# Token choice and expert MLPs in one block, with plain scatters into one cleared array per expert

### What is the reference?

```python
def _L1_ffn_ref(x, Wr, W1, b1, W2, b2):        # B*S = 4096 tokens, D = 128, E = 8
    k = max(4, ceil(N * 2.0 / E))              # 1024 tokens for each expert
    xt = x.reshape(N, D)
    scores = softmax(xt @ Wr, axis=-1)
    G, idx = top_k(scores.T, k)                # [8, 1024]
    X_in = xt[idx]
    h = gelu(einsum('ekd,edh->ekh', X_in, W1) + b1[:, None, :], approximate=False)   # hidden 512
    X_e = einsum('ekh,ehd->ekd', h, W2) + b2[:, None, :]
    contrib = (G[..., None] * X_e).reshape(E * k, D)
    out = zeros((N, D)).at[idx.reshape(-1)].add(contrib)

x = x + 0.5 * _L0_ffn_ref(_layernorm(x), ...)
x = x + _L0_attn_ref(_layernorm(x), ...)
x = x + 0.5 * _L0_ffn_ref(_layernorm(x), ...)
x = x + 0.5 * _L1_ffn_ref(_layernorm(x), ...)      # "ffn0"
x = x + _L1_attn_ref(_layernorm(x), ...)
x = x + 0.5 * _L1_ffn_ref(_layernorm(x), ...)      # "ffn1", the last layer
```

### What was edited?

Choice and experts become one stage. The search step forms its next candidates in one operation, and its loop is unrolled. Chosen tokens are ranked once, over those above and those equal to the threshold together. Slots are sorted expert by expert, with one-hot columns of 64 in place of 128, and only token numbers are sorted: the gates are stored beside the normed rows and come with the gather. The gathers of the first three experts are issued as soon as their numbers are there, while TensorE's expert work waits for all eight. Each expert has an array of its own of 4096 rows in DRAM, which is cleared first; its rows go there by plain scatters, without addition; the whole array is then loaded and added to x by VectorE. x is no longer stored before the experts.

```diff
-def choose_tokens(nc, C, name, logits, cap, slot_id, slot_gate):
...
+def token_experts(nc, C, name, logits, x, xn_rows, sums, W1, b1col, W2, bias_at, out=None):
...
+            @block.sync
+            def _(sp):
+                def weights(e):
+                    u = e % 2
+                    sp.dma_start(w1[:, u, :], W1[e, :, :]).then_inc(s_w[u], 16)
+                    sp.dma_start(w2[:, u, :, :], W2[e, :, :].rearrange("(c f) d -> f c d", f=P)).then_inc(s_w[u], 16)
+                for e in range(2):
+                    weights(e)
+                sp.wait_ge(s_gate, 1)
+                sp.dma_start(xn_rows[:, D:ROW].rearrange("(t p) e -> p t e", p=P), gate[:, :, :]).then_inc(s_gates, 16)
+                sp.wait_ge(s_zero, 1)
+                for e in range(E):
+                    sp.dma_start(sums[e].rearrange("(p a n) d -> p a (n d)", p=P, n=8), spread(zero[:, :], nt // 8, 1))\
+                        .then_inc(s_clear[e], 16)
+                def load(e):
+                    u = e % 2
+                    rows = sums[e].rearrange("(t p) d -> p t d", p=P)
+                    sp.wait_ge(s_sc[e], HI * 16)
+                    for k in range(4):
+                        if e >= 2:
+                            sp.wait_ge(s_added, (e - 2) * 4 + k + 1)
+                        part = slice(k * nt // 4, (k + 1) * nt // 4)
+                        sp.dma_start(got[:, u, part, :], rows[:, part, :]).then_inc(s_in[u][k], 16)
+                for e in range(E):
+                    if e + 2 < E:
+                        sp.wait_ge(s_y, 2 * e + 2)
+                        weights(e + 2)
+                    load(e)
+                if out is not None:
+                    rows = out.rearrange("(t p) d -> p t d", p=P)
+                    for k in range(4):
+                        part = slice(k * nt // 4, (k + 1) * nt // 4)
+                        sp.wait_ge(s_added, (E - 1) * 4 + k + 1)
+                        sp.dma_start(rows[:, part, :], x[:, part, :]).then_inc(s_back, 16)
+                    sp.wait_ge(s_back, 64)
...
+                def gather(e):
+                    pool.wait_ge(s_ids, e + 1)
+                    for k in range(HI):
+                        pool.indirect_dma_start(
+                            xg[:, e % G, k, :], None, xn_rows,
+                            bass.IndirectOffsetOnAxis(ap=ids[:, e, k:k + 1], axis=0)).then_inc(s_g[e % G][k // 4], 16)
+                def scatter(e):
+                    pool.wait_ge(s_clear[e], 16)
+                    for k in range(HI):
+                        if k % 4 == 0:
+                            pool.wait_ge(s_yev, 2 * e + k // 4 + 1)
+                        pool.indirect_dma_start(
+                            sums[e], bass.IndirectOffsetOnAxis(ap=ids[:, e, k:k + 1], axis=0),
+                            y[:, e % 2, k, :], None).then_inc(s_sc[e], 16)
+                pool.wait_ge(s_gates, 16)
+                for e in range(G):
+                    gather(e)
+                for e in range(E):
+                    scatter(e)
+                    if e + G < E:
+                        gather(e + G)
...
             @block.tensor
...
+                for e in range(E):
+                    pe.wait_ge(s_fields, e // 2 + 1)
+                    pe.wait_ge(s_hot, e + 1)
+                    if e >= 2:
+                        pe.wait_ge(s_ids, e - 1)
+                    for t in range(nt):
+                        for v in range(2):
+                            mm = pe.matmul(p_got[e % 2][LO * v:LO * v + LO, :, :], hot_lo[:, e % 2, t, :],
+                                           fields[:, e // 2 % 2, :, v:16:2, (e % 2) * nt + t],
+                                           start=(t == 0), stop=False, skip_group_check=True)
...
+                pe.wait_ge(s_ids, E)
+                transposes(0)
+                for n in range(UNITS):
+                    first(n)
+                    if n + 1 < UNITS:
+                        transposes(n + 1)
+                    if n:
+                        second(n - 1)
+                second(UNITS - 1)
...
             @block.vector
...
+                for n in range(DIGITS):
+                    tried = cand[:, n % 2, :] if n else C["digit_i"][:, 0, :]
+                    with nc.allow_low_precision("counts up to 256"):
+                        for d in range(3):
+                            dve.tensor_scalar(hit[:, d, :], score_T[:, :], tried[:, d + 1:d + 2].bitcast(F32), 0.0,
+                                              ALU.is_ge, ALU.add, accum_out=cnt[:, d:d + 1]).then_inc(s_cnt, 1)
+                    dve.wait_ge(s_sum, n + 1)
+                    step(dve.scalar_tensor_tensor(kept[:, :], p_sum, float(cap), C["digit"][:, n, 1:4],
+                                                  ALU.is_ge, ALU.mult))
+                    step(dve.tensor_reduce(add[:, :], kept[:, :], AXX, ALU.max))
+                    step(dve.scalar_tensor_tensor(cand[:, (n + 1) % 2, :], C["digit_i"][:, n + 1, :], tried[:, 0:1],
+                                                  add[:, :].broadcast_to([P, 4]), ALU.bitwise_or, ALU.bitwise_or))
...
+                def columns(j):
+                    if j >= 2:
+                        dve.wait_ge(s_pick, 2 * j - 2)
+                    own = hi_bf[:, 2 * j:2 * j + 2, :].rearrange(flat)
+                    step(dve.tensor_tensor(hot[:, :, :], spread(own, 16, 1), hi_no[:, :, :], ALU.is_equal))
+                    step(dve.tensor_scalar(fields[:, j % 2, 0, :, :], hot[:, :, :], pcol[:, 0:1], None, ALU.mult))
+                    step(dve.tensor_tensor(fields[:, j % 2, 1, :, :], hot[:, :, :], spread(tile_no[:, :], 16, 1), ALU.mult))
+                    dve.sem_inc(s_fields, 1)
+                def expert_ids(e):
+                    dve.wait_ge(s_pick, e + 1)
+                    step(dve.tensor_copy(pick[:, :, :], p_got[e % 2]))
+                    dve.scalar_tensor_tensor(ids[:, e, :], pick[:, 1, :], float(P), pick[:, 0, :], ALU.mult, ALU.add)\
+                       .then_inc(s_ids, 1)
+                    dve.wait_ge(s_ids, e + 1)
+                for e in range(E):
+                    if e % 2 == 0:
+                        columns(e // 2)
+                    dve.wait_ge(s_wide, e + 1)
+                    if e >= 2:
+                        dve.wait_ge(s_pick, e - 1)
+                    dve.tensor_tensor(hot_lo[:, e % 2, :, :], spread(lo_no[:, :], nt, 1), lo_wide[:, e % 2, :, :],
+                                      ALU.is_equal).then_inc(s_hot, 1)
+                    if e:
+                        expert_ids(e - 1)
+                expert_ids(E - 1)
+                def keep(n):
+                    dve.wait_ge(s_tp, n + 1)
+                    if n >= 2:
+                        dve.wait_ge(s_h, (n - 1) * NL)
+                    dve.tensor_copy(xgT[:, n % 2, :], ps[:, n % 2, :]).then_inc(s_tev, 1)
+                def scale(n):
+                    e, g = n // 2, n % 2
+                    dve.wait_ge(s_y, n + 1)
+                    if e >= 2:
+                        dve.wait_ge(s_sc[e - 2], HI * 16)
+                    dve.tensor_tensor(y[:, e % 2, 4 * g:4 * g + 4, :],
+                                      ps[:, 2 + g, :].rearrange("p (k d) -> p k d", k=4),
+                                      xg[:, e % G, 4 * g:4 * g + 4, D + e:D + e + 1].broadcast_to([P, 4, D]), ALU.mult)\
+                       .then_inc(s_yev, 1)
+                def add_sums(e, k):
+                    part = slice(k * nt // 4, (k + 1) * nt // 4)
+                    dve.wait_ge(s_in[e % 2][k], (e // 2 + 1) * 16)
+                    if e:
+                        dve.wait_ge(s_added, (e - 1) * 4 + k + 1)
+                    dve.tensor_tensor(x[:, part, :], x[:, part, :], got[:, e % 2, part, :], ALU.add).then_inc(s_added, 1)
+                keep(0)
+                for n in range(UNITS):
+                    if n + 1 < UNITS:
+                        keep(n + 1)
+                    if n:
+                        scale(n - 1)
+                        back = n - 6
+                        if back >= 0:
+                            for k in range(2):
+                                add_sums(back // 2, 2 * (back % 2) + k)
+                scale(UNITS - 1)
+                for back in range(UNITS - 6, UNITS):
+                    for k in range(2):
+                        add_sums(back // 2, 2 * (back % 2) + k)
...
-        xn_rows = nc.dram_tensor("xn_rows", [nt * P, D], F32, kind="Internal").ap()
-        acc_rows = nc.dram_tensor("acc_rows", [nt * P, D], F32, kind="Internal").ap()
+        xn_rows = nc.dram_tensor("xn_rows", [nt * P, D + 8], F32, kind="Internal").ap()
+        sums = [nc.dram_tensor(f"sums{e}", [nt * P, D], F32, kind="Internal").ap() for e in range(8)]
...
-                norm_stage(nc, C, name + "n", x, router=wr[:, :], logits=logits, norm_to_dram=xn_rows,
-                           x_to_dram=acc_rows, loads=[(b1col[:, :, :], a["c_fb1"])])
```

(154 more changed lines are left out.)

360 lines of the change are left out of this document (55 added, 305 removed).

### What did one profiled run look like?

One profiled execution on the slowest core, in us unless ns is written; L12 is line 12 of the kernel. 1 busy time (PEld: TensorE's weight loads), 2 busy tenths in 40 slices (PEclk: granted clock), 3 DMA queues, 4 the chain that ended last, 5 costly groups with the idle time before them and its releaser, 6 DMA issues. The chain is left out here.

```text
span 1999.5 us, 45280 instructions
## 1 busy us (share of the span) xinstructions
PE 1391.1 (70%) x14672; PEld 796.1 (40%) x14672; DVE 1012.5 (51%) x2593; ACT 808.4 (40%) x1401; POOL 764.5 (38%) x1215
## 2 busy tenths in 40 slices
PE   2865699996893039776175899884999783059773
PEld 1333234342341025454033566543664451036442
DVE  5466577774546771110654577475882326841110
ACT  1445377775451043111163677662552421142220
POOL 3441355554260047787011122101440100337885
PEclk9988699999896559888576999877998896569887
DMA  4006322220002013333263222052540011013333
GB/s 127 11 5 223 100 71 65 65 64 13 11 0 85 0 32 65 62 61 32 57 211 117 78 90 93 15 190 97 161 139 0 11 36 49 0 45 62 60 62 67
DMA packets 147373, 136.64 MB, mean 68 GB/s; under 512 B 17191, under 2 KB 134572, under 8 KB 147246
## 3 DMA queue, kind: packets, MB, share of 16 engines
q1 hardware_dynamic: 124750, 118.67, 18.8%
q0 software_dynamic: 22528, 16.79, 6.3%
HBM read 75.89 MB, written 60.82 MB: 68 GB/s over the span
## 5 line engine op out<-in xcount | busy, mean ns | idle before, releaser
L1640 DVE TENSOR_REDUCE attw_minus_max<-attw_banks 128x2 f32<-128x640 f32 (+1 forms) x192 | 178.5, 955 | 66.6 <-PE attw_banks L1415 61.9
L1617 ACT ACTIVATE attw_weights<-attw_banks 128x768 f32<-128x768 f32 (+1 forms) x192 | 165.0, 880 | 60.2 <-PE attw_banks L1449 57.6
L1640 DVE TENSOR_REDUCE two_minus_max<-two_banks 128x4 f32<-128x768 f32 x128 | 119.1, 953 | 77.5 <-PE two_banks L1415 77.4
L1378 POOL TENSOR_SCALAR_AFFINE_SELECT attw_weights<-attw_weights 128x512 f32<-128x512 f32 x192 | 117.6, 637 | 96.9 <-ACT attw_weights L1617 96.2
L1617 ACT ACTIVATE two_weights<-two_banks 128x768 f32<-128x768 f32 (+1 forms) x128 | 114.4, 918 | 42.7 <-PE two_banks L1415 42.2
L868 POOL DMA_INDIRECT acc_rows<-ffn1m_y,ffn1m_ids_added x64 | 100.4, 1569 | 22.0 <-issue 19.1
L868 POOL DMA_INDIRECT acc_rows<-ffn0m_y,ffn0m_ids_added x64 | 100.1, 1564 | 22.1 <-issue 19.4
L1430 PE MATMUL attw_banks<-attw_k_rows,attw_q_rows 64*64 64x320 bf16 (+1 forms) x1024 | 71.3, 313 | 39.1 <-DMA attw_k_rows<-k_stack 27.8
L963 ACT ACTIVATE ffn1m_hidden<-ffn1m_banks,ffn1m_b 128x512 f32<-128x512 f32 x64 | 41.7, 689 | 132.1 <-POOL ffn1m_b L858 106.0
L963 ACT ACTIVATE ffn0m_hidden<-ffn0m_banks,ffn0m_b 128x512 f32<-128x512 f32 x64 | 41.5, 689 | 132.2 <-POOL ffn0m_b L858 106.1
L925 PE MATMUL ffn1m_banks<-ffn1m_xgT,ffn1m_w 128*128 128x512 f32 x128 | 72.1, 715 | 32.2 <-ACT ffn1m_hidden L963 30.5
(11 more groups left out here) (532 smaller groups left out, 3305.8 us busy)
## 6 DMA issues: line engine op xcount, KB each, us to landing
attw_q_rows<-q_stack SPq DMA_DIRECT2D x32, 256.0 KB, 2.8
attw_k_rows<-k_stack SPq DMA_DIRECT2D x32, 256.0 KB, 3.0
two_q_rows<-q_stack SPq DMA_DIRECT2D x32, 256.0 KB, 2.8
two_k_rows<-k_stack SPq DMA_DIRECT2D x32, 256.0 KB, 3.0
two_q_rows<-q_stack SPq DMA_DIRECT2D x64, 128.0 KB, 2.7
two_k_rows<-k_stack SPq DMA_DIRECT2D x64, 128.0 KB, 2.8
q_stack<-two_parts SPq DMA_DIRECT2D x16, 384.0 KB, 2.8
k_stack<-two_parts SPq DMA_DIRECT2D x16, 384.0 KB, 3.1
```

The lines of the kernel that those rows point to most:

```text
L1378: ins = pool.affine_select(out=o, in_=o, compare_op=ALU.is_ge, fill=0.0, base=0, pattern=[[0, 4], [over_q, P]], channel_multiplier=over_k)
L1617: act.activation(pt[:, (g * U + n) % NB, :, 0:w], ps[:, 2 * pair:2 * pair + 2, 0:w], ACT.Exp, scale=SCALE).then_inc(s_exp, 1)
L1640: dve.tensor_reduce(nmax[:, g % 2, :, 4 * prl:4 * prl + 4][:, :, tiles], ps[:, 2 * pair:2 * pair + 2, 0:count * w].rearrange("p a (i w) -> ...
```

### How long did it take before?

| | |
|---|---|
| median of three executions | 1984.59 us |
| the profiled execution | 2001.15 us |
| its span | 1999.5 us |
| granted TensorE clock, mean | 0.832 |
| TensorE busy | 1391.1 us, 70% |
| VectorE busy | 1012.5 us, 51% |
| ScalarE busy | 808.4 us, 40% |
| GpSimd busy | 764.5 us, 38% |
| moved by DMA | 136.64 MB, mean 68 GB/s |

### What was expected?

GpSimd, issuing every row transfer, was taken to bound both token-expert blocks, with TensorE binding next. Per block 20 + 10 + 10 = 40 us, less 2 for additions, so 76 us in all: 1984.6 to about 1908 us, range 1860 to 1955.

### Faster or slower?

Faster: a run takes 8.0% less time than it did.

The kernel after takes 1826.78 us (median of four, 1823.5 to 1840.04) against 1987.82 us for the kernel before in the same comparison: a ratio of 0.9202, 95% interval 0.9149 to 0.9255.

A forecast was written before the change was run, and what follows sets the result against it.

The forecast's parts named there:

- about 20 were forecast for each: Choice, each block: about 10 us from early gathers and no barrier, about 10 from search step, ranking and gate fields.
- GpSimd binds the expert stages, and a plain scatter costs what a gather does: Token-expert blocks: GpSimd issues every transfer; adding scatter 1569 ns, plain one estimated at a gather's 967 ns.
- Of 38 us less GpSimd work in a block only about 20 come back, since TensorE then binds: Expert stages: 64 x 0.6 = 38 us less GpSimd work per block, 20 us of it expected back.
- The bound that was read: Experts: TensorE's idle time before the first layer's matmuls, 32.2 us, of which 20 were expected back.
- The one-hot selection gains little, since 32 comparisons took 39 us: Selection in the choice: little gain; 32 comparisons took 39 us, 256 matmuls 203 ns each.
- The feared 512 small matmuls: Selection: 512 smaller matmuls may pace it; in the unfavourable case they take 10 us longer than the old ones.
- Shorter search steps, one ranking and no gate fields give about 10 us: Choice, each block: shorter search step, single ranking and missing gate fields give about 10 us more.
- Gathers ahead and one barrier less give about 10 us: Between choice and experts: first three experts gathered during the choice, barrier gone, about 10 us per block.
- 32 MB more per block find room, and VectorE's additions cost 2 us: Clearing and loading fit, DMA share being 0.02 in choice, 0.37 among experts; additions cost 2 us per block.
- The end of the block, forecast as even: Block's end: a load, four additions and a store cost about what the shorter queue of scatters saves.
- The strongest way to the other side, about 2010 us: Plain scatters no cheaper, loads and additions delaying rows, selection matmuls 10 us longer: about 2010 us; over 0.5% slower 0.06.

### Why the direction was right and the size too small

The forecast was 1908 us, 76 us faster; the kernel takes 1827, 161 us faster. Two causes make up nearly all of it. The first was forecast: scatters without addition. With them alone the kernel before fell from 1989 to 1917 us, and with adding ones the kernel after rose from 1827 to 1899 us, so they are worth 72 us of the 161. The second and larger one, 83 us, is a choice that is shorter by 42.0 and 41.2 us in the two blocks (search, ranking, selection and first gathers), where about 20 were forecast for each. Of the 85 us that the forecast lacked, 43 lie in the choice, most of them in the one-hot selection, which was to gain little; 31 lie among the experts, 8 in the ends and 4 in the norms. Step by step:

- *GpSimd binds the expert stages, and a plain scatter costs what a gather does.* Right. Its median is 0.97 us against 1.56 for the adding one and 0.94 for a gather; the mean is 1.09 us, since some run into VectorE's additions.
- *Of 38 us less GpSimd work in a block only about 20 come back, since TensorE then binds.* This step was too small. The experts' stretch fell by 33.6 and 33.2 us, and in the kernel before with plain scatters alone the saving came back whole, in ffn1 29.1 us in the stretch and 8.6 us in the queue of scatters after it. The bound that was read, TensorE's 32.2 us of waiting, left out that TensorE's own time falls once it is fed: 155.8 us busy at a granted clock of 0.89 before, 147.2 us at 0.96 after, for the same 768 matmuls. Of the 33.2 us in ffn1, 24.4 are idle time (32.2 before, 7.8 after) and 8.6 are busy time. Right behind a wait of 3.25 us for ScalarE, eight first-layer matmuls of the kernel before took 6.61 us at a granted clock of 0.55; eight equal ones without a wait took 3.70 us, in a stretch at 1.00. The Trainium skill, TensorE: Matmul & The Clock Gate, part 1, describes the two clock levels, 1.2 GHz of an idle engine and 2.4 GHz of a busy one; by that a fed TensorE does more per microsecond, and the two rows agree.
- *The one-hot selection gains little, since 32 comparisons took 39 us.* This step failed. The 39 us were read as the comparisons' cost, from a mean of 1129 ns for 24 of them. Their median was 0.68 us; the first four of the 32 took over 4 us each because four GpSimd multiplications of 4.1 to 4.5 us ran beside them. With those moved to VectorE and nothing else changed, the comparisons took 23.6 us from first to last in place of 37.9, and the kernel 1971 us in place of 1989. A sign of it stood in the rows of before: TensorE was idle for 25.1 us until GpSimd's multiplications were done. The change leaves GpSimd no multiplications there and halves the comparisons' columns: the selection went from 42 to 23 us. How the 19 us divide between the absent multiplications, the fewer columns and the fields that are no longer sorted was not tried apart. The feared 512 small matmuls took 203 ns each but overlapped, 14.7 us in all. The Trainium skill, SBUF — State Buffer, section "SBUF: two separate sides", calls the port pair that VectorE and GpSimd share "an **exclusive lock**, not a bandwidth split"; by that and by the condition given there, a VectorE instruction with two inputs in SBUF beside a GpSimd one that reads SBUF, a comparison waits for a whole multiplication, and the trace agrees, with one comparison ended for each multiplication.
- *Shorter search steps, one ranking and no gate fields give about 10 us.* Too small: 5.2 to 5.6 us in the search and 10 us in the ranking, and the gate work's part of the selection besides. These sizes are read from the traces of before and after; no run took the search step or the ranking alone.
- *Gathers ahead and one barrier less give about 10 us.* Nearly: 7.1 and 7.2 us. With the kernel's first gathers held back until all eight experts were chosen, TensorE waited 7.8 us for them and the blocks got 9.2 and 6.1 us longer.
- *32 MB more per block find room, and VectorE's additions cost 2 us.* Right in sense: TensorE's waits in the experts' stretch are 1.7 us for transposed rows and 5.8 us for gathers. The end of the block, forecast as even, was 0.8 us shorter in ffn1 and 7.1 us shorter in ffn0, where x no longer comes back from DRAM. Against the kernel before with plain scatters alone, whose ends were 21.2 us in ffn1 and 19.1 in ffn0, the last load and additions cost 8 and 5 us: that is what correct sums by plain scatters cost here.
- *The strongest way to the other side, about 2010 us.* Only one of its terms had a price, 10 us for the selection's matmuls, so the sum cannot be redone. None came: the plain scatter was cheaper, the selection shorter, and TensorE's waits for rows among the experts stayed at 7.5 us.

Added up for ffn1: 33.2 experts + 18.7 selection + 10.1 ranking + 5.2 search + 7.2 gathers + 1.9 norm + 0.8 end = 77.1 us, and 84.4 us for ffn0 in the same way.

How much of the clock's rise belongs to the fuller work of TensorE and how much would have come anyway was not tried apart.

### What carries over to other kernels?

When one engine's issuing binds a stage, ask what the next engine's time is when it is fed, not what it was while it waited: here 38 us saved on GpSimd came back in full, 29 of them in a stretch of 188 us that later ran in 155 with TensorE busy for 147. Look at the minimum, median and maximum of a group before its mean is taken for a cost: here a maximum of 4.5 us beside a median of 0.68 was a collision, and the timeline of the other engine at those microseconds named it. Work put on a spare engine is not free for its neighbour: the field multiplications ran on GpSimd beside VectorE, and cost VectorE 14.3 us to save it 7.7.

### What did the runs show of the hardware?

- A scatter of 128 rows that adds in DRAM holds GpSimd for a median of 1.56 us, a plain one for 0.97 us, in both kernels; a gather 0.94 to 0.96 us.
- VectorE's comparison of 128x1024 bf16 elements takes 0.68 us, or 1.21 us where its second input is not widened first, and 4.1 to 4.7 us beside a GpSimd multiplication of 128x2048 bf16.
- It goes the other way too, but not always. Beside VectorE's additions of 128x1024 f32 (two in 2.35 us) some scatters of GpSimd take up to twice their time. In the kernel after 34 of the 128 scatters overlap such an addition; 19 of them took 1.1 to 2.0 us and 15 stayed at 0.97, and none of the 94 others took over 1.0. The lines show one of each, and all 19 began while an addition was running. TensorE has no wait for a scatter in that stretch; what it cost the kernel was not tried.

```profile
1710.47 0.96 POOL L661 DMA_INDIRECT sums<-ffn1m_y,ffn1m_ids  x1 [0.30 <-issue]
1711.74 2.00 POOL L661 DMA_INDIRECT sums<-ffn1m_y,ffn1m_ids  x1 [0.30 <-issue]
...
1710.55 2.35 DVE L892 TENSOR_TENSOR all_x<-all_x,ffn1m_sums 128x1024 f32<-128x1024 f32 x2
```
